# Edge attention: the difference of two gathered rows is formed by TensorE products instead of by VectorE

## What was changed

The tile `diff`, its semaphore and VectorE's subtraction go. A second constant, minus the identity, is made once. For each 128 features TensorE accumulates two float32 products in PSUM: the source rows times the identity and the destination rows times minus the identity; the result is the turned difference. TensorE now waits itself for the gathers, and the buffer of the source rows is free when TensorE has turned them. The turning of the destination rows stays a transpose.

```diff
+                    nc.vector.tensor_scalar(neg_ident[:], ident[:], -1.0, None, ALU.mult)
...
-                            after(pool, diff_ready, i - 1)
+                            after(pool, t_ready, Q * (i - 1))
...
-                        if runs(i, 0, S):
-                            q = b % 2
-                            dve.wait_ge(hs_got[q], 64 * (b_count(i, b, 0, 2) + 1))
-                            dve.wait_ge(nd_got[b], 64 * (b_count(i, b, 0) + 1))
-                            after(dve, t_ready, Q * (i - 1))
-                            nc.vector.tensor_tensor(diff[q][:], hs[q][:], nd[b][:, :, 0, :], ALU.subtract
-                                                    ).then_inc(diff_ready, 1)
...
                     def turn_in(g, b, c):
                         q = b % 2
-                        pe.wait_ge(diff_ready, g + 1)
                         after(pe, ht_ready, Q * g + c - 1)
                         for k in range(K):
-                            nc.tensor.transpose(ps_t[c % 2][:, k * P:(k + 1) * P], diff[q][:, c, k * P:(k + 1) * P], ident[:])
+                            of = ps_t[c % 2][:, k * P:(k + 1) * P]
+                            nc.tensor.matmul(of, hs[q][:, c, k * P:(k + 1) * P], ident[:], start=True, stop=False)
+                            nc.tensor.matmul(of, nd[b % U][:, c, 0, k * P:(k + 1) * P], neg_ident[:], start=False, stop=True)
...
                             g = i - 1
+                            pe.wait_ge(hs_got[(b - 1) % 2], 64 * (b_count(i, b, 1, 2) + 1))
+                            pe.wait_ge(nd_got[(b - 1) % U], 64 * (b_count(i, b, 1) + 1))
                             for c in range(Q):
                                 turn_in(g, b - 1, c)
```

More of the change, by code:

```diff
@@ L105, in gat_then_gcn_kernel @@
         before = sb(top, "before", [P, P])
+        neg_ident = sb(top, "neg_ident", [P, P])
         with ExitStack() as st, nc.Block() as block:
@@ L950, in gat_then_gcn_kernel @@
                 nd = [sb(st, f"ndg{b}", [P, Q, 2, D]) for b in range(U)]
-                diff = [sb(st, f"diff{b}", [P, Q, D]) for b in range(2)]
                 ht = sb(st, "ht", [P, Q, 2 * K, P])
@@ L1004, in gat_then_gcn_kernel @@
                 acc_sent = [sem(f"acc_sent{b}") for b in range(2)]
-                (diff_ready, t_ready, ht_ready, l_ready, d_ready, leaky_ready, low_ready, pair_ready, fwd_ready,
+                (t_ready, ht_ready, l_ready, d_ready, leaky_ready, low_ready, pair_ready, fwd_ready,
                  peak_ready, arg_ready, wt_ready, carry_ready, den_ready, dt_ready, rden_ready, msg_ready, head_ready, acc_ready,
@@ L1010, in gat_then_gcn_kernel @@
                     sem("g_" + n) for n in (
-                        "diff t ht l d leaky low pair fwd peak arg wt carry den dt rden msg head acc tail an y ystats ymoments vy ry nby "
+                        "t ht l d leaky low pair fwd peak arg wt carry den dt rden msg head acc tail an y ystats ymoments vy ry nby "
                         "yn xg x1 x1stats x1moments vx rx rxd nbx n1 init fixgot fixzero fixstep fixturn fixexp fixcopied"
@@ L1014, in gat_then_gcn_kernel @@
                 LAGE = 6
+                ON_PE = 4
                 def by_head(ap):
```

## The computation

```python
h = relu(layernorm(x))
hw = (h @ W).reshape(n, 4, 64)
e = leaky_relu((hw * a_src).sum(-1)[src] + (hw * a_dst).sum(-1)[dst], 0.2)
alpha = softmax of e over the edges of each dst
out = segment_sum(hw[src] * alpha, dst)
x = x + layernorm(out + h @ W_res + biases) * gamma + beta
```

## Baseline

| | before |
|---|---|
| time, median of 3 | 3845.67 us |
| profiled execution: its time, its span | 3846.2 us, 3844.5 us |
| whole span: TensorE, VectorE, ScalarE, GpSimd busy | 81%, 82%, 63%, 79% |
| 2200 to 2600 us (within the edge stage): TensorE, VectorE, ScalarE, GpSimd busy | 358.54, 332.20, 222.16, 257.12 us |
| granted TensorE clock there | 0.80 |
| VectorE waiting for the logits, 2200 to 2900 us | 68.2 us, 20 times, at most 3.48 us |
| TensorE waiting for ScalarE's copies, 2200 to 2900 us | 56.6 us, 41 times, at most 2.6 us |

### One profiled run, no edit

The page is one execution under the profiler, slowest core; times in us unless marked ns, Lnnn a source line. Parts: engine busy times, 40 slices in busy tenths (PEclk is TensorE's granted clock), DMA queues, the critical chain, the costliest instruction groups (busy, mean ns, idle before and its releaser), DMA issues. The chain is left out here.

```text
span 3844.5 us, 65867 instructions
## 1 busy us (share of the span) xinstructions
PE 3095.0 (81%) x14210; PEld 2219.5 (58%) x14210; DVE 3150.5 (82%) x9459; ACT 2430.8 (63%) x6300; POOL 3036.2 (79%) x3463
## 2 busy tenths in 40 slices
PE   3999999999999999999998598888998000377777
PEld 2666666666666666666665477777777000244444
DVE  5999998999999999989997688888888555677776
ACT  3888888888898888888887355555555333111110
POOL 4999999999999999989996566666665577677777
PEclk8999999999999999999999777788877555678788
DMA  4776776677777767766775455555555588677775
GB/s 124 254 255 247 259 255 246 250 255 257 253 254 257 254 248 257 256 246 248 256 256 198 123 183 191 191 183 186 187 181 169 186 284 280 244 243 248 249 248 183
DMA packets 243906, 878.81 MB, mean 229 GB/s; under 512 B 51561, under 2 KB 55499, under 8 KB 218712
## 3 DMA queue, kind: packets, MB, share of 16 engines
q1 hardware_dynamic: 177592, 726.01, 52.9%
q0 software_dynamic: 66208, 151.80, 12.8%
HBM read 312.76 MB, written 568.62 MB: 229 GB/s over the span
## 5 line engine op out<-in xcount | busy, mean ns | idle before, releaser
L805 PE MATMUL ps_y<-w_ya,h0t 128*128 128x256 f32 x3136 | 712.9, 380 | 3.9 <-DVE ps_y L567 3.9
L781 PE MATMUL ps_z<-h1t,w 128*128 128x512 f32 x1568 | 708.1, 594 | 0.0
L805 PEld LDWEIGHTS ps_y<-w_ya,h0t 128*128 128x128 f32 x3136 | 582.7, 191 | 76.4 <-DVE ps_y L567 4.1
L710 ACT ACTIVATE n<-x,nb,r 128x256 f32<-128x256 f32 x784 | 406.5, 589 | 179.9 <-DVE nb L542 179.8
L667 POOL TENSOR_TENSOR nd<-xg,beta_b 128x512 f32<-128x512 f32 x392 | 490.4, 1268 | 0.0
L781 PEld LDWEIGHTS ps_z<-h1t,w 128*128 128x128 f32 x1568 | 283.8, 191 | 282.9 <-issue 282.9
L632 POOL TENSOR_TENSOR r<-ve,neg_half 128x4 f32<-128x4 f32 x392 | 401.5, 1024 | 30.7
L731 ACT ACTIVATE nd<-xg,nb,r 128x256 f32<-128x256 f32 x784 | 404.0, 586 | 28.7 <-DVE nb L572 28.7
L1064 POOL DMA_INDIRECT ndg<-nodes,index x197 | 198.0, 1005 | 265.3 <-DVE x1e L1285 181.5
L1757 ACT ACTIVATE ut<-h2ps_t 128x512 f32<-128x512 f32 x100 | 57.2, 596 | 462.4 <-PE h2ps_t L1776 462.2
L561 DVE SCALAR_TENSOR_TENSOR x<-ps_y,ry,nd 128x256 f32<-128x256 f32 x784 | 339.9, 475 | 2.1 <-POOL ry L632 2.1
(11 more groups left out here) (298 smaller groups left out, 7403.8 us busy)
## 6 DMA issues: line engine op xcount, KB each, us to landing
nodes<-nd SPq DMA_DIRECT2D x196, 1024.0 KB, 3.9
xg<-in_x SPq DMA_DIRECT2D x196, 512.0 KB, 6.4
rows<-n SPq DMA_DIRECT2D x196, 512.0 KB, 4.7
out_x<-og SPq DMA_DIRECT2D x196, 512.0 KB, 6.4
partial<-acc SPq DMA_DIRECT2D x49, 544.0 KB
x_slots<-x1e SPq DMA_DIRECT2D x49, 512.0 KB
rows<-n1e SPq DMA_DIRECT2D x49, 512.0 KB, 5.5
h1own<-rows SPq DMA_DIRECT2D x49, 512.0 KB, 5.5
```

Source lines behind the costliest of these rows:

```text
L710: last = nc.scalar.activation(n1[c][:, t, 0:D], x1[c][:, t, :], ACT.Relu, bias=nb1[c % 2][:, t:t + 1], scale=r1[c % 2][:, t:t + 1])
L781: last = nc.tensor.matmul(ps_z[m][:], w_12[:, k, m * P:(m + 1) * P], h1t[c % 2][:, k, :, :].rearrange("p t n -> p (t n)"), start=k == 0, s ...
L805: last = nc.tensor.matmul(o, h0t[c % 2][:, h * HT + t, k, :], w_sum[:, k, :], start=False, stop=t == HT - 1 and k == K - 1, skip_group_che ...
```

## Expected

TensorE was taken to become the edge stage's limit at 15 to 16 us a step with its clock staying high; every step about 15.5 us, 1.5 us less in 49 steps, some 74 us, gives 3772 us, range 3735 to 3850.

## Timing with the edit

Change in run time: -2.8%.

| | before | after |
|---|---|---|
| time, median | 3845.2 us (4 runs) | 3736.74 us (4 runs, 3733.75 to 3741.16) |
| ratio, 95% interval | | 0.9718, 0.9701 to 0.9735 |
| span of the profiled execution | 3844.5 us | 3732.3 us |
| edge stage, from the first to the last softmax (48 steps) | 811.7 us, 16.91 us a step | 700.2 us, 14.59 us a step |
| granted TensorE clock in that stretch | 0.81 | 1.00 |

A forecast was written before the change was run, and what follows sets the result against it.

The forecast's parts named there:

- the long wait: Edge stage, TensorE between its turns: waits 2.55 us for ScalarE's copies, then clock 0.50 for 12 us; expected to go.
- the gap: Edge stage: TensorE's wait for ScalarE's copies, 2.55 us, which the 24 new passes per step, 3.1 us, would fill.
- a TensorE-bound step: Edge stage: TensorE becomes the limit at 15 to 16 us, every step about 15.5 us; VectorE's short step about 14.4 us.
- The 24 added passes: TensorE, each edge step: 8 passes become 32; estimated 0.13 us each, 3.1 us per step at full clock.
- The old work: TensorE's 68 instructions per edge step before the change, put at 12.9 us from the short step's 15.35/81 us.
- The way to a slower kernel: Edge stage: a wait remains, half clock every second step, added passes cost double; 19 us step, 3940 us; slower 0.22.

## Looking back

### Why the prediction was right, and where it fell short

The forecast was 3772 us with a range of 3735 to 3850 us; measured were 3736.74 us, 108.5 us less than before instead of the forecast 74 us, and only 1.7 us inside the range.

The main cause is TensorE's clock. Before, TensorE stood still for about 2.5 us in every second step of the edge stage, waiting for ScalarE to copy turned rows out of PSUM, and soon behind it for another 0.8 us, waiting for VectorE to read its results out of PSUM; then it ran at 1.2 GHz (granted clock 0.50) for some 12 us. The stage's clock was 0.81 and its steps took 16.91 us. After, TensorE never waits there, the clock is 1.00, and a step takes 14.59 us: 2.32 us x 48 = 111 us. That it is not less work on VectorE is shown by the run that only added the products' passes to TensorE and took nothing from VectorE: the clock went to 1.00 and the kernel was 91 us faster (3754.4 us). That it is the clock more than the waiting itself is shown by the run that only left out the subtraction, with 8 transposes per step as before: TensorE was idle for 70.9 us of the stage instead of 83.8 us, but the same work took it 636.2 us instead of 727.9 us, at a mean clock of 0.93 instead of 0.81. In the whole change the idle 83.8 us went too, and TensorE's busy time fell from 727.9 to 700.2 us although 24 passes per step were added, an estimated 128 us (24 passes x 0.111 us from one start to the next x 48 steps).

Point by point:

- That the long wait brings the half clock, and that it would go: right. In both kernels with waits of about 2.5 us, the one before and the one with the subtraction put back unread, the clock fell to 0.50 behind them in every second step and was 0.81 over the stage; in the three kernels with more passes on TensorE, where at most 4.0 us of waiting was left in the stage, it was 1.00. The second wait, of 0.8 us for VectorE, the prediction did not name; it came and went with the first, and no run tells the two apart. The Trainium skill, page "TensorE: Matmul & The Clock Gate", section "HAM oscillation — how this bites in real kernels", describes a matmul kernel in which TensorE waits for a DMA in each round of its loop and is throttled again each time. The trace before agrees in kind, with a wait for copies in place of a DMA: in the stretch from 2200 to 2800 us VectorE waited for slow logits 17 times in 35 steps.
- That the added passes are what fills the gap: right, but not the only way, and this the prediction did not see. With the subtraction removed alone (the destination rows are then left out of the difference), and the turns left as 8 transposes per step, the kernel took 3736.85 us, as with the whole change. VectorE then comes to the softmax 1.0 to 1.6 us sooner after the logits, TensorE's wait shrinks from about 2.5 to between 0.65 and 1.56 us, and the clock falls in 7 of 41 steps only. With the subtraction put back as work that nobody reads, the time was 3844.19 us, as before. So 1.21 us of VectorE work per step decided over 107 us, though it adds up to only 59 us itself (49 steps).
- Both halves together gain no more than the removal alone. On TensorE the passes cost about 0.7 us per step at full clock (14.6 us against 13.9 us), and what they give back is the last of the half-clock stretches (mean of 14.59 us a step against 14.73 us). That is 6.9 us less for the stage in the two profiled executions, and nothing that the medians show: 3736.74 us and 3736.85 us.
- What was wrong was the size of a TensorE-bound step, put at 15 to 16 us, 15.5 in the sum. The 24 added passes were estimated at 0.13 us each, 3.1 us; they start 0.111 us apart, 2.7 us. The old work was put at 12.9 us a step from a step with clock 0.96 and a short wait in it; at full clock it is 14.6 - 2.7 = 11.9 us. Together 14.6 us, and 0.9 us x 49 = 44 us of further gain; 7 us of it go off because a step before took 16.91 us and not 17.05 us. The rest is about the 35 us that the forecast fell short.
- The way to a slower kernel, half-clock stretches that go on under more passes (3940 us), did not come about: in both kernels that had the products the clock stayed at 1.00 in the stage.

### What to carry to other kernels

When neighbouring steps of a loop take different times, look at the granted clock by step before looking at any engine's share of busy time: here a 2.5 us wait of TensorE cost more than the wait, because the next 12 us ran at half clock. This wait could be shortened from two sides, by less work on an engine in the chain that TensorE waits for (here VectorE, whose softmax ScalarE's copies stand behind) and by more work on TensorE itself, and the two gains did not add up. Undo each half of such a change alone before calling one of them the cause.

### What was not expected of the hardware

- More TensorE work made the same kernel faster: 24 passes more per step with VectorE's work unchanged took the edge stage from 811.7 to 717.3 us.
- A stretch of transposes held the clock as products did: with the 32 product passes per step made as transposes, 4.46 us of nothing but transposes in each step of 14.5 us, the stage ran at clock 1.00 and the kernel took 3729.25 us. The Trainium skill, page "TensorE: Matmul & The Clock Gate", section "Part 4: PE-mode transpose", says that a transpose does not count as busy for the clock in the same way; in this kernel, with some 10 us of products between two such stretches, the measurement shows no such effect. Longer stretches were not tried.
- A pass of a float32 128x128 product starts 0.111 us after the one before, as a transpose does; the product takes twice a transpose's time and is recorded as two passes (656 records for 328 products).
- With the subtraction removed alone, TensorE waited for the copies 0.65 to 1.56 us and then about 0.8 us for VectorE in nearly every step, and the clock fell in only 7 of 41 steps, every fifth or sixth. The steps with a fall had waits for the copies of 0.65 to 0.94 us, and the eight longest, 1.39 to 1.56 us, had none. So the length of one wait does not decide it; what does was not settled.
